# Last layer's router rows stored and spread before the stacks of head groups two to four

## The chip, the cores and the metric
The kernel runs on all 8 cores of one Trainium2 chip, each core with its own copy of the program. The metric is the device time of the slowest core in microseconds; a lower one is better.

## The reference
Four layers, each of the form x = x + mixer(layernorm(x)) * silu(ffn(layernorm(x))), on x of 4 batches x 1024 tokens x 128. The mixers are a selective scan (layer 0), linear attention (1), softmax attention (2) and causal softmax attention with rotary features (3); the feed-forward parts are mixtures of experts. What matters here is the last layer:

```python
q = gelu(concat(q_c, q_r)); k = gelu(concat(k_c, k_r))      # 16 heads of 8
scores = einsum('bhqd,bhkd->bhqk', q, k) / sqrt(8), causal
out = einsum('bhqk,bhkd->bhqd', softmax(scores), v) @ wo + bo
...
scores = softmax(xt @ gate_w.T)                             # 8 experts
topk_w, topk_i = top_k(scores, 2)
combine = (one_hot(topk_i, 8) * topk_w[..., None]).sum(axis=1)
a = silu(einsum('nd,edf->enf', xt, gate_k)) * einsum('nd,edf->enf', xt, up_k)
y = einsum('end,ne->nd', einsum('enf,efd->end', a, down_k), combine)
shared = silu(xt @ sh_gate) * (xt @ sh_up) @ sh_down
```

## The kernel before
Two cores share a batch: in the last layer each takes the 512 queries of its half (QT = 4 tiles of 128) against all 1024 keys. Activations lie as features x tokens in SBUF.

`project_rotary` makes queries and keys, splits each into three bf16 parts (`Split`), stores these in DRAM (`scratch3q`, `scratch3k`, L1812) and loads the first *stack*. A stack (`Stacks`, L1820) is the operand of one group of four heads (GH = 4, NG = 4 groups): 3 loads of queries (L1838, 96 KB each, 24 rows) and 9 loads of keys (L1847, 64 KB each, 8 rows). The router's combine weights are made there too.

`attend` (L2179) then runs the attention and, beside it, the experts of the same layer (`Experts`, L1661), in an order made by `attention_order` (L2111) that all engines follow. A *find* computes a tile of scores on PE (L2312) whose maximum over the keys DVE takes (L2403, L2408); when a head is complete, POOL splits the maxima into three bf16 parts (`split_maxima`, L2272 to L2277), PE turns them (L2303) and POOL moves them into the stack (L2285). Scores (L2327), exponentials and sums follow a whole group later. A *gate* step of the side experts is two products of one block on PE (L1703), tanh on ACT (L1727), two products on DVE (e_sg L1741, e_prod L1750), and two steps later (LAG = 2) the down product on PE (L1718), which adds into `side.acc`. The last layer has 34 blocks, of which the first two are the shared expert. From the third on POOL weighs a block first (L1771, `Experts.gpsimd`): e_hid = e_prod * wide. `wide` holds the router's row of each expert, spread over 128 partitions. It comes about so: after the first two finds PE turns the weights (L1532), ACT copies the rows to SBUF (L1547), SP stores them to the DRAM table (`sync_store`, L1487, 16 KB), waits until this has landed and loads each of the 8 rows into all 128 partitions (`spread`, L1496, 8 transfers of 256 KB). POOL waits for all eight ahead of the third block:

```python
if k == self.shared:
    self.router.wait_wide(pool)
```

The experts' weights come in groups of four blocks (`Experts.load`, L1693, 768 KB each). Two groups are loaded in `project_rotary`, the other seven (the last has 384 KB) at the end of SP's queue ahead of the results; PE waits for a group at its first block, so for the third group at the ninth gate step. PE waits for a stack at the first find of its group (`stacks.loaded`), for the second stack at the fifth head.

SP issues these transfers in the order in which they are written. Its part of `attend` is the place of the change.

Of the kernel before, what the change touches and what calls it, by code (L numbers as in the profile page):

```python
# [97 lines left out]
def load(eng, sem, pairs):  # L98

    for dst, src in pairs:  # L100
        eng.dma_start(dst, src).then_inc(sem, 16)
# [2077 lines left out]
def attend(nc, io, tag, vst, stacks, num, den, causal, router, side, scale=1.0, queries=L, accs=None, lead=LEAD_PLAIN):  # L2179
# [4 lines left out]
    chunks, NG = queries // CH, NH // GH  # L2184
# [15 lines left out]
    with stage(nc, "a" + tag) as (sb, ps, sem):  # L2200
# [37 lines left out]
        with nc.Block() as block:  # L2238
            @block.sync
            def _(sp):  # L2240
                def store(it):
                    qc, hg = divmod(it, NG)
                    sp.wait_ge(acc_read, it + 1)
                    for hh in range(GH):
                        row = (hg * GH + hh) * HD
                        for i, dst in enumerate((num, den)):
                            sp.dma_start(dst[row:row + HD, qc * CH:(qc + 1) * CH],
                                         accs[32 * hh + HD * i:32 * hh + HD * (i + 1), it % 2, :]
                                         ).then_inc(acc_out[it % 2], 16)

                if causal:
                    load(sp, hide_in, [(hide[:, :], io["hide"])])
                    load(sp, mask_in, [(mask[:, :, :], io["mask"])])
                stacks.load(sp, 1)
                router.sync_store(sp)
                for hg in range(2, NG):
                    stacks.load(sp, hg)
                router.spread(sp)
                side.load(sp, EARLY_PARTS, len(side.w_in))
                for e in order:  # L2260
                    if e[0] == "sum" and e[2] == KT - 1:
                        store(e[1])
                for i in range(2):
                    sp.wait_ge(acc_out[i], STORES * (NPASS // 2))
# [544 lines left out]
```

## Time and profile before

| what | us |
|---|---|
| median of 3 runs | 1196.32 (1189.95 to 1197.93) |
| the profiled execution | 1206.24 |
| its span, core 6, first to last instruction | 1204.1 |
| spans of cores 0 to 7 | 1177.7, 1192.7, 1177.2, 1190.9, 1186.0, 1181.4, 1204.1, 1203.7 |
| last layer's attention on core 6 | 998.8 to about 1192 |
| busy on core 6: PE, DVE, ACT, POOL | 1042.8, 705.9, 511.2, 269.6 |

The profile is of one execution; its time is above the median of the runs, and differences are read within it. A timeline row is: start, duration, engine, line, operation, output<-input, shapes, count, and in brackets the idle time of the engine just before it and what ended it. SPq and POOLq are queues of transfers: their duration is that of the issue alone. Rows with a count merge neighbours of one kind, so their duration runs from the first start to the last end.

### The profile page before, as it was taken

How to read it: one execution, taken by the hardware profiler on the slowest of the kernel's cores; microseconds unless marked ns; L12 is line 12 of the kernel's file. 1: busy time of each engine (PE TensorE's matmuls, PEld its weight loads, DVE VectorE, ACT ScalarE, POOL GpSimd, SP SyncE). 2: the span in 40 equal slices, each digit the busy share in tenths (PEclk: the TensorE clock that was granted, in tenths of full speed). 3: DMA queues.
4: the chain of work that ended last, by engine and by line, in shares of the span. 5: the costliest groups of instructions: out<-in, count | busy, mean ns of one | idle time of the engine just before them, and what ended most of it. 6: DMA issues, size and time to landing. Idle time of an engine off the chain costs nothing. (4 is left out here: it accounts for less than half of the span.)

```text
span 1204.1 us, 12620 instructions; the slowest of 8 cores (1177.2 to 1204.1 us)
## 1 busy us (share of the span) xinstructions
PE 1042.8 (87%) x4002; PEld 419.8 (35%) x4002; DVE 705.9 (59%) x1215; ACT 511.2 (42%) x879; POOL 269.6 (22%) x409
## 2 busy tenths in 40 slices
PE   7787887898999999999995639999999676799995
PEld 4322222455333444344444112333332142244432
DVE  3788999575233333333334637888896275577723
ACT  4365666412224333433324015666666441144451
POOL 0345776400000000000000112323222010443431
PEclk8887999977887999999998558999999887899997
DMA  4301000301500000000005860000000056500000
GB/s 121 73 0 28 0 1 0 121 3 69 180 1 0 1 0 1 1 1 1 1 0 125 140 143 1 5 6 6 7 6 7 8 148 178 198 1 6 6 5 16
DMA packets 20986, 48.65 MB, mean 40 GB/s; under 512 B 8497, under 2 KB 11306, under 8 KB 18546
## 3 DMA queue, kind: packets, MB, share of 16 engines
q1 hardware_dynamic: 19384, 47.68, 15.3%
q8 instruction: 32, 0.52, 0.2%
q0 software_dynamic: 1536, 0.16, 0.1%
q14 instruction: 34, 0.28, 0.1%
HBM read 42.93 MB, written 3.16 MB: 38 GB/s over the span
## 5 line engine op out<-in xcount | busy, mean ns | idle before, releaser
L2368 ACT ACTIVATE a_prob<-a_score 128x512 f32<-128x512 f32 (+3 forms) x384 | 182.7, 546 | 117.2 <-PE a_score L2327 78.6
L1376 DVE TENSOR_TENSOR f_hid<-f_pw,f_sg 128x512 f32<-128x512 f32 x160 | 106.9, 689 | 211.7 <-PE f_pw L1224 106.8
L2408 DVE TENSOR_REDUCE a_mx<-a_ring 128x1 f32<-128x512 f32 x288 | 186.1, 683 | 56.4 <-PE a_ring L2312 54.6
L1317 ACT ACTIVATE f_sg<-f_pg 128x512 f32<-128x512 f32 x162 | 96.2, 597 | 200.3 <-PE f_pg L1264 200.3
L2312 PE MATMUL a_ring<-e_kst,e_qst 72*128 72x512 bf16 x352 | 138.7, 408 | 30.8 <-DMA e_qst<-scratch2q 18.9
L2327 PE MATMUL a_score<-e_qst,e_kst 75*128 75x512 bf16 (+3 forms) x384 | 132.8, 361 | 23.6 <-DMA e_qst<-a_mrow 18.5
L1233 PE MATMUL f_acc<-f_hid,f_late 128*128 128x512 f32 x216 | 115.1, 617 | 0.0
L1264 PE MATMUL f_pg<-xn,f_late 128*128 128x512 f32 x216 | 113.2, 606 | 1.9 <-ACT f_sg L1317 1.9
L1866 POOL MEMSET vst<- 128x2048 f32 x2 | 3.6, 1804 | 421.9 <-POOLq L64 421.9
L2344 PE MATMUL a_acc<-a_prob,vst 128*32 128x512 f32 (+3 forms) x768 | 93.7, 561 | 0.0
L1771 POOL TENSOR_TENSOR e_hid<-e_prod,wide 128x512 f32<-128x512 f32 x48 | 60.9, 1271 | 116.6 <-DVE e_prod L1750 90.1
L2312 PEld LDWEIGHTS a_ring<-e_kst,e_qst 72*128 72x128 bf16 x352 | 35.1, 100 | 140.0 <-DVE a_mx L2408 67.8
L1741 DVE SCALAR_TENSOR_TENSOR e_sg<-e_th,a_ring 128x512 f32<-128x512 f32 x50 | 34.4, 688 | 82.9 <-ACT e_th L1727 82.9
L743 POOL TENSOR_TENSOR ms_hc<-ms_hs,ms_c_sb 128x1024 f32<-128x1024 f32 x31 | 73.1, 2358 | 33.1 <-DVE ms_hs L766 33.1
L1727 ACT ACTIVATE e_th<-a_ring 128x512 f32<-128x512 f32 x50 | 29.9, 597 | 113.3 <-PE a_ring L1703 112.1
L1703 PE MATMUL a_ring<-xn_own,e_w 128*128 128x512 f32 x136 | 68.1, 625 | 1.9 <-DVE a_mx L2403 1.2
L1233 PE MATMUL f_acc<-f_hid,e_early 128*128 128x512 f32 x108 | 62.8, 666 | 1.8 <-DVE f_hid L1376 1.8
L1264 PE MATMUL f_pg<-xn,e_early 128*128 128x512 f32 x108 | 61.2, 652 | 2.5 <-ACT f_sg L1317 2.5
L659 PE MATMUL ms_p_y<-ms_hc,ident 128*128 128x512 f32 x124 | 60.5, 610 | 3.0 <-POOL ms_hc L743 2.2
L2327 PEld LDWEIGHTS a_score<-e_qst,e_kst 75*128 75x128 bf16 x384 | 37.2, 98 | 71.0 <-ACT a_prob L2368 21.5
L1264 PEld LDWEIGHTS f_pg<-xn,f_late 128*128 128x128 f32 x216 | 41.9, 194 | 55.7 <-issue 47.4
L710 ACT ACTIVATE ms_decay<-delta,a_neg 128x512 f32<-128x512 f32 x64 | 43.9, 687 | 39.8 <-DVE ms_hs L766 39.8
(357 smaller groups left out, 1428.4 us busy)
## 6 DMA issues: line engine op xcount, KB each, us to landing
e_w<-in_e_w SPq DMA_DIRECT2D x10, 768.0 KB, 11.4
f_late<-in_e_w SPq DMA_DIRECT2D x6, 1152.0 KB, 16.0
wide<-table SPq DMA_DIRECT2D x24, 256.0 KB, 14.0
e_early<-in_e_w SPq DMA_DIRECT2D x3, 1152.0 KB, 12.7
e_kst<-scratch2k SPq DMA_DIRECT2D x36, 64.0 KB
e_qst<-scratch2q SPq DMA_DIRECT2D x12, 192.0 KB
e_kst<-scratch3k SPq DMA_DIRECT2D x36, 64.0 KB
wide<-table SPq DMA_DIRECT2D x16, 128.0 KB, 4.4
```

What stands on the lines that cost most here:

```text
L743: pool.tensor_tensor(hc[:, m % BUF, :], hs[:, m % BUF, :], c_sb[:, m % 2, :], ALU.mult).then_inc(hc_ready, 1)
L1233: pe.matmul(acc[:, :], weight(r, 1), hid[:, k % BUF, :], start=(r == 0), stop=(r == NB - 1)).then_inc(down_mm, 1)
L1264: pe.matmul(pg[:, k % 2, :], weight(r, 0), cut(xn, c), start=True, stop=True).then_inc(gate_mm, 1)
L1317: act.activation(sg[:, k % BUF, :], pg[:, k % 2, :], ACT.Silu).then_inc(sg_ready, 1)
L1376: dve.tensor_tensor(hid[:, k % BUF, :], pw[:, r % QUAD, :], sg[:, k % BUF, :], ALU.mult).then_inc(hid_ready, 1)
L1703: pe.matmul(ring.bank(entry), self.w[:, r, i, :], self.xn[:, c * CH:(c + 1) * CH], start=True, stop=True).then_inc(ring.filled, 1)
L1771: pool.tensor_tensor(self.hid[:, k % 2, :], self.prod[:, k % 2, :], self.wide[:, (r - self.shared) // self.repeat, c * CH:(c + 1) * CH], A ...
L2312: mm = pe.matmul(slot[:, 0:k1 - k0], qst[0:ROWS, h, q0:q0 + P], kst[0:ROWS, h, k0:k1], start=True, stop=True)
L2327: mm = pe.matmul(slot[:, 0:CH - lo], kst[:, h, g * P:(g + 1) * P], qst[:, h, qc * CH + lo:(qc + 1) * CH], start=True, stop=True)
L2344: mm = pe.matmul(acc[32 * hh:32 * hh + 32, lo:CH], vst[:, g, h0 + hh, :], prob[:, g % 2, hh, lo:CH], start=(g == 0), stop=(g == KT - 1), s ...
L2368: act.activation(prob[:, g % 2, hh, lows[g]:CH], score[:, n % NSC, 0:CH - lows[g]], ACT.Exp, scale=scale).then_inc(prob_ready, 1)
L2408: dve.tensor_reduce(mx[:, hh, qt, half:half + 1], slot[:, 0:k1 - k0], AX.X, ALU.max).then_inc(ring.emptied, 1)
```

## The change
For the last layer (the causal one) SP's order becomes: hide and mask tables, row store, wait for its landing, spread, stacks of groups two, three and four, expert weights. For layer 2, which is not causal, the order stays. No other engine's instructions change.

```diff
                 if causal:
                     load(sp, hide_in, [(hide[:, :], io["hide"])])
                     load(sp, mask_in, [(mask[:, :, :], io["mask"])])
-                stacks.load(sp, 1)
-                router.sync_store(sp)
-                for hg in range(2, NG):
-                    stacks.load(sp, hg)
-                router.spread(sp)
+                if causal:
+                    router.sync_store(sp)
+                    router.spread(sp)
+                    for hg in range(1, NG):
+                        stacks.load(sp, hg)
+                else:
+                    stacks.load(sp, 1)
+                    router.sync_store(sp)
+                    for hg in range(2, NG):
+                        stacks.load(sp, hg)
+                    router.spread(sp)
                 side.load(sp, EARLY_PARTS, len(side.w_in))
```

SP's queue at the start of the last layer's attention, before (`table` and `wide` are the router's table and its spread rows, `e_qst` and `e_kst` a stack's queries and keys, `e_w` the experts' weights):

```order
L101 DMA a_hide<-in_hide 128x512
L101 DMA a_mask<-in_mask 128x256
L1838 DMA e_qst<-scratch3q 24x2048 x3
L1847 DMA e_kst<-scratch3k 8x4096 x9
L1487 DMA table<-wide 8x512
L1838 DMA e_qst<-scratch3q 24x2048 x3
L1847 DMA e_kst<-scratch3k 8x4096 x9
L1838 DMA e_qst<-scratch3q 24x2048 x3
L1847 DMA e_kst<-scratch3k 8x4096 x9
L1496 DMA wide<-table 128x512 x8
L1693 DMA e_w<-in_e_w 128x1536 x6
L1693 DMA e_w<-in_e_w 128x768
```

The same queue with the change:

```order
L101 DMA a_hide<-in_hide 128x512
L101 DMA a_mask<-in_mask 128x256
L1487 DMA table<-wide 8x512
L1496 DMA wide<-table 128x512 x8
L1838 DMA e_qst<-scratch3q 24x2048 x3
L1847 DMA e_kst<-scratch3k 8x4096 x9
L1838 DMA e_qst<-scratch3q 24x2048 x3
L1847 DMA e_kst<-scratch3k 8x4096 x9
L1838 DMA e_qst<-scratch3q 24x2048 x3
L1847 DMA e_kst<-scratch3k 8x4096 x9
L1693 DMA e_w<-in_e_w 128x1536 x6
L1693 DMA e_w<-in_e_w 128x768
```

The store and the spread moved up by 12 and 36 transfers; the first stack shown moved back by 9, the other two by 8 each, and the weights stand where they stood.

POOL's instructions at the same place, the same before and with the change (`a_neg` to `a_mparts` are the split maxima of the second head, `e_hid` the first two weighed blocks):

```order
L2285 DMA e_qst<-a_mrow 3x4x128
L2272 TENSOR_SCALAR a_neg<-a_mxf 128x4
L2273 CAST a_mparts<-a_neg 128x4
L2274 TENSOR_TENSOR a_nrest<-a_neg,a_mparts 128x4
L2276 CAST a_mparts<-a_nrest 128x4
L2277 TENSOR_TENSOR a_mparts<-a_nrest,a_mparts 128x4
L1771 TENSOR_TENSOR e_hid<-e_prod,wide 128x512 x2
L2285 DMA e_qst<-a_mrow 3x4x128
```

Nothing moved here: the first e_hid, which waits for the spread, stands behind the second head's maxima.

## Rows read from the trace of the kernel before

**Rows 1.** Spans of the cores and mean granted TensorE clock, three of eight.
```profile
core 1: 1192.7 us, clock 0.922
...
core 6: 1204.1 us, clock 0.903
core 7: 1203.7 us, clock 0.903
```

**Rows 2.** Timeline of PE on core 6, last layer's attention.
```profile
1022.96 1.95 PE L1703 MATMUL a_ring<-xn_own,e_w 128*128 128x512 f32 x4 [0.29 <-DVE a_mx L2403]
1030.15 2.07 PE L1718 MATMUL a_e_acc<-e_hid,e_w 128*128 128x512 f32 x2 [5.24 <-POOL e_hid L1771]
...
1036.20 1.02 PE L1718 MATMUL a_e_acc<-e_hid,e_w 128*128 128x512 f32 x2
...
1043.13 1.02 PE L1718 MATMUL a_e_acc<-e_hid,e_w 128*128 128x512 f32 x2
...
1045.50 1.95 PE L1703 MATMUL a_ring<-xn_own,e_w 128*128 128x512 f32 x4 [0.37 <-DVE a_mx L2408]
1047.29 1.02 PE L1718 MATMUL a_e_acc<-e_hid,e_w 128*128 128x512 f32 x2
```

**Rows 3.** Timeline of POOL on core 6, around the first weighed block.
```profile
1023.81 0.20 POOL L2277 TENSOR_TENSOR a_mparts<-a_nrest,a_mparts 128x4 bf16<-128x4 f32 x1
1028.84 2.49 POOL L1771 TENSOR_TENSOR e_hid<-e_prod,wide 128x512 f32<-128x512 f32 x2 [4.83 <-DMA wide<-table]
```

**Rows 4.** Windows, core 6: length, busy PE PEld DVE ACT POOL, clock, DMA share, GB/s.
```profile
1012.00:1014.00 2.00, 1.47 (x5) 0.33 (x3) 1.29 (x4) 0.60 (x1) 0.52 (x3) 1.00 0.54 135
...
1030.00:1032.00 2.00, 1.85 (x2) 0.65 (x3) 0.69 (x1) 0.00 (x0) 1.32 (x2) 0.50 1.02 310
```

**Rows 5.** Timeline of SP's queue on core 6.
```profile
1005.81 0.26 SPq L1487 DMA_DIRECT2D table<-wide  x1
1006.11 1.11 SPq L1838 DMA_DIRECT2D e_qst<-scratch3q  x3
...
1010.31 1.11 SPq L1838 DMA_DIRECT2D e_qst<-scratch3q  x3
...
1014.90 4.41 SPq L1496 DMA_DIRECT2D wide<-table  x8
```

**Rows 6.** Timeline of SP's queue on core 6, store and spread of the first layer.
```profile
45.96 0.33 SPq L1487 DMA_DIRECT2D table<-wide  x1
47.88 7.28 SPq L1496 DMA_DIRECT2D wide<-table  x16
```

**Rows 7.** Core 6, by tile: spread; then landings of spread, late weights, early weights.
```profile
L1496 SPq DMA_DIRECT2D wide<-table x8: 320/427/738, 1014.9 to 1018.6; - x8
...
DMA to landing us min/median/max: 6.4/7.4/10.2
...
DMA to landing us min/median/max: 11.4/16.2/20.1
...
DMA to landing us min/median/max: 7.2/8.0/8.7
```

**Rows 8.** Timeline of core 7: SP's queue, POOL, PE's ninth gate step.
```profile
1001.42 0.26 SPq L1487 DMA_DIRECT2D table<-wide  x1
1001.73 1.34 SPq L1838 DMA_DIRECT2D e_qst<-scratch3q  x3
...
1007.28 1.34 SPq L1838 DMA_DIRECT2D e_qst<-scratch3q  x3
...
1028.37 2.49 POOL L1771 TENSOR_TENSOR e_hid<-e_prod,wide 128x512 f32<-128x512 f32 x2 [6.98 <-DMA wide<-table]
...
1045.01 1.95 PE L1703 MATMUL a_ring<-xn_own,e_w 128*128 128x512 f32 x4 [0.37 <-DVE a_mx L2408]
```

**Rows 9.** Timeline of core 1: SP's queue and POOL.
```profile
1000.72 4.03 SPq L1496 DMA_DIRECT2D wide<-table  x8
...
1018.19 2.48 POOL L1771 TENSOR_TENSOR e_hid<-e_prod,wide 128x512 f32<-128x512 f32 x2 [9.05 <-DMA wide<-table]
```

## The prediction
> **What bounds the kernel now.** I read the spans of the cores first: cores 6 and 7 end last, at 1204.1 and 1203.7 us, and the next, core 1, is 11.4 us shorter [rows 1]. So core 6 sets the time, with core 7 right behind, and I read these two. The change touches only the last layer's attention, which begins at about 998 us on core 6. There the timeline of PE shows one long hole: the gate and up products of the fifth block of the side experts (L1703) end at 1024.91, and the next instruction, the down product of the third block (L1718, the first that reads e_hid), starts at 1030.15 after 5.24 us of idle time, released by POOL [rows 2]. POOL in turn has written the last of the split maxima at 1024.01 (1023.81 + 0.20) and then waits 4.83 us for the DMA wide<-table, until 1028.84 [rows 3]. So the chain is: spread lands, POOL multiplies (1.27 us), PE goes on. The windows say what comes after: PE's granted clock is 1.00 in the window 1012 to 1014 and 0.50 in the window 1030 to 1032, which is the level of 1.2 GHz [rows 4]. The spread is late because of where it stands in SP's queue: the row store is issued at 1005.81, right behind it come two stacks of 12 transfers each (1006.11 to 1014.86), and only then the eight transfers of the spread, 1014.90 to 1019.31 [rows 5].
>
> **Part 1: the spread moves ahead.** Removed from between store and spread: the 24 transfers of stacks 3 and 4, 8.7 us of SP's issuing [rows 5]. Stack 2, which stood ahead of the store, moves behind too, but the store was not waiting for it: SP sat idle for the rows. What is late next for the spread is the landing of the store, for which SP waits. In the last layer that wait isn't visible, since 24 transfers covered it. The nearest row is the same pair in the first layer with nothing between: store issued at 45.96, spread at 47.88, so 1.92 us [rows 6]. The bound from below is the store's own issue (0.26 us), from above the 8.7 us that a weights' load of 48 times its size took to land [rows 7]; I take 1.92, since only the hide and mask tables are in flight ahead of the store. The spread is then issued from 1007.73 to 1012.14, 7.2 us earlier.
>
> When does it land? Before, the first of its eight transfers took 6.4 us and the last, issued at 1018.6, 10.2 us, so that all were in by 1028.8, which is where POOL starts [rows 7]. From first issue to last landing that is 13.9 us, with two stacks still draining in front. With the same 13.9 us, 1007.73 becomes 1021.7, with the drain in front gone it is earlier. POOL is free at 1024.01 at the earliest, as the split maxima of the second head stand ahead of the multiplication. Both cases therefore end alike: the wait for the DMA goes, and what is late next is POOL's own order. POOL multiplies from 1024.01, PE starts the down product at about 1025.3 instead of 1030.15: **4.8 us** on core 6. On core 7 the same: store at 1001.42, spread from 1003.3, even with the 15.4 us it took before (1012.93 to 1028.37) in by 1018.8, POOL free at 1021.39, so its 6.98 us of waiting go [rows 8].
>
> **Part 2: the clock.** After the hole PE runs at half clock. From the down product that ends the hole (1030.15) to the next one (1036.20) it takes 6.05 us; the same set (a down product, a turn, three tiles, gate and up) from 1043.13 to 1047.29 takes 4.16 us at full clock [rows 2]. If the hole is gone the clock has no reason to fall there: it was 1.00 in the busy stretch before [rows 4]. That gives another **1.9 us** on core 6 and as much on core 7 (bounds: 0 if the clock falls anyway, 3.0 if all of the 6.05 us halved; I take the pair's 1.9).
>
> **Part 3: what moves back.** The three stacks and the seven expert-weight transfers are issued later. A stack costs SP 4.20 us on core 6 (1006.11 to 1010.31) and 5.55 us on core 7 (1001.73 to 1007.28) [rows 5, 8]. After the spread (1012.2) that gives 1012.2 to 1024.8 for the stacks on core 6 and weights from 1024.8 instead of 1019.35, 5.4 us later. On core 7 the spread ends at about 1007.3, the stacks at 1023.9, and the weights start there instead of 1016.88, 7 us later.
> Stack 2 is wanted by the first tile of the fifth head, just ahead of the ninth gate product, so at about 1045 before and 1038 after; it is issued by 1016.4, and with the longest landing of any row here, 20.1 us, it is in by 1036.5: it costs nothing. Stacks 3 and 4 belong to later passes.
> The weights are the place to watch. The third group of four blocks is wanted by the ninth gate product: 1045.50 on core 6, which becomes 1045.5 - 4.8 - 1.9 = 1038.8 [rows 2]. Their landing took 11.4 us for the first, with 2 MB of spread in front, and 20.1 us for the last; with nothing in front, ahead of the attention, two of them took 7.2 to 8.7 us [rows 7]. From 1024.8 that is 1032 to 1036.2, so 2.6 us or more are left: cost 0. On core 7 the product at 1045.01 becomes 1036.1, and weights issued at 1023.9 land from 1031.1 on; with the 11.4 us, at 1035.3. If they were late by a microsecond or two there, core 7 has it to spare, since it ends 0.4 us earlier and gains 2.2 us more.
>
> **The sum.** 4.8 + 1.9 = 6.7 us on core 6: 1204.1 becomes 1197.4; core 7 gains 8.9 us and comes to 1194.8; core 1 stays far below. Core 6 still sets the end. The profiled execution took 1206.24 us, 2.1 us around its span, and would take 1199.5. It lies 9.9 us above the median of the runs shown, 1196.32; the difference carried over to the median gives 1189.6 us, 0.6% less. About 1% (12 us) is what a measurement of this kernel can tell from no change.
>
> **Rivals.**
> - *The spread lands little sooner.* On core 1 it took 17.5 us from first issue (1000.72) to POOL's start (1018.19) [rows 9]. The transfers read one 16 KB table 128 times and could be slow whatever stands ahead of them. With 17.5 us core 6 would have it at 1025.2, POOL would still wait 1.2 us, and with the clock kept the gain is 5.5 us: 1190.8. If the clock falls as well, 3.6 us: 1192.7. For it speaks that row; against it, that core 1 had two stacks in front.
> - *The stacks drain slowly and hold up the weights.* While only stacks were moving, the window shows a DMA share of 0.54 and 135 GB/s [rows 4]. If that is all that stack transfers can move, three in a row (3 x 864 KB = 2.59 MB) need 19 us behind a spread that lands near 1020, and the first weights are in at 1041, 2 us for themselves counted: PE waits 2.2 us at the ninth gate and the gain is 4.5 us, 1191.8. For it: the share is low although work is queued. Against: SP issues a stack in 4.2 us, and this may be all that limits the rate. The Trainium skill, "DMA: Bandwidth & Descriptors", section "Why a DMA increments its semaphore by 16 and not by 1", speaks for this rival: a copy is split over at most 16 engines, over so many as divide its outermost dimension, and these are the lowest-numbered ones. By that the stacks' keys (8 rows) load 8 engines of 16, and the weights, which need all, find those 8 behind. The share of 0.54 agrees; that the weights suffer no row here shows.
> - *Slower: the weights come late for the ninth gate.* Place: PE's wait for the third group. It eats the whole gain when the first weights land later than 1038.8 + 6.7 = 1045.5, 20.7 us after their issue; beyond it each microsecond is one lost. With 24 us it is 1048.8 and the kernel takes 3.3 us more: 1199.6. For it: 20.1 us was seen, for the last of seven. Against: that one had six in front, and the first had 11.4.
> - *Nothing moves* because the store is the slow part, for whose landing the spread waits: 1196.3. It would have to take over 9 us; the first layer shows 1.92 [rows 6].
>
> **Chances.** Forecast (wait gone, clock kept, weights in time) 0.70; the spread only partly earlier 0.11; weights held up by the stacks, the rival that the skill's rule speaks for, 0.08; nothing moves 0.04; weights so late that it is slower 0.07. The three runs before spread over 8 us, so a gain of 6.7 us may be read as over 12 us in perhaps 0.14 of cases, and the late weights as over 12 us of loss hardly ever; that gives faster by over 1% 0.14, within 1% 0.82, slower by over 1% 0.04. The range goes from 1182 (the gain of 9 us that core 7 has, and the runs' spread) to 1197.5 (nothing gained).
>
> **What would show it.** Right: SP issues the spread about 2 us behind the store; POOL's wait for wide<-table is gone on core 6; the first down product that reads e_hid starts within 2 us of the fifth gate's end; PE's clock is 1.00 in the 6 us behind it; no wait of PE for e_w at the ninth gate or for a stack at the fifth head. Wrong: a POOL wait for the spread of over 2 us, a PE wait for e_w or e_kst, the clock at 0.50 after 1025, or core 6 shorter by under 3 us up to the first scores.

## The result, and the profile after

With the change the kernel takes 1185.28 us, median of 12 runs (1183.31 to 1207.13), against 1197.35 for the kernel before, also 12 runs (1189.95 to 1282.94): a ratio of 0.9921 with a 95% interval of 0.9900 to 0.9942. In some executions the cores of half the chip are granted a lower clock and take longer; the ratio and its interval leave these out, the medians don't. By the ratio it is 9.4 us less, where 6.7 us were forecast; both are under the 12 us that the forecast took as the least that can be told from no change, though the interval excludes 1. The profiled execution took 1183.94 us.

Cores of the changed kernel, spans and mean granted clock, those that answer to [rows 1] and the one that ends last:

```profile
core 1: 1176.0 us, clock 0.931
...
core 5: 1181.8 us, clock 0.927
core 6: 1180.9 us, clock 0.927
core 7: 1172.1 us, clock 0.930
```

Cores 6 and 7 no longer stand apart. They are 23 and 32 us shorter than in [rows 1], far more than the place of the change can give: in [rows 1] their clock was 0.903, now it is 0.927 and 0.930. Most of what set them apart before was lost long ahead of the change. Windows of core 6 and of core 2 in the kernel before, with the columns of [rows 4]:

```profile
300.00:400.00 100.00, 98.14 (x210) 37.20 (x210) 31.75 (x49) 32.21 (x51) 0.00 (x0) 0.81 0.17 58
```

```profile
300.00:400.00 100.00, 96.27 (x256) 38.70 (x255) 38.34 (x59) 37.12 (x60) 0.00 (x0) 1.00 0.08 26
```

PE is busy for over 96 us of these 100 on both cores, at a clock of 0.81 on core 6 and 1.00 on core 2, and core 6 gets through 210 matmul rows where core 2 gets through 256. Core 6 came to layer 2's row store 24.7 us later than core 2 (674.1 against 649.4 us). So two profiled executions must not be subtracted by their spans here; the comparison has to be made inside the stage.

The changed kernel has six lines more in front of `attend`'s later ones, so L2409 is L2403 of before and L2283 is L2277. PE on core 6, changed kernel, timeline, to be read against [rows 2]:

```profile
1002.87 1.95 PE L1703 MATMUL a_ring<-xn_own,e_w 128*128 128x512 f32 x4 [0.29 <-DVE a_mx L2409]
1005.19 1.12 PE L1718 MATMUL a_e_acc<-e_hid,e_w 128*128 128x512 f32 x2 [0.37 <-POOL e_hid L1771]
...
1008.96 1.02 PE L1718 MATMUL a_e_acc<-e_hid,e_w 128*128 128x512 f32 x2
...
1015.89 1.02 PE L1718 MATMUL a_e_acc<-e_hid,e_w 128*128 128x512 f32 x2
...
1020.68 2.82 PE L1703 MATMUL a_ring<-xn_own,e_w 128*128 128x512 f32 x4 [2.79 <-DMA e_w<-in_e_w]
1023.29 1.92 PE L1718 MATMUL a_e_acc<-e_hid,e_w 128*128 128x512 f32 x2
```

The hole of 5.24 us is now 0.37 us, and from the down product behind it to the next it takes 3.77 us (1005.19 to 1008.96) where it took 6.05. But there is a new hole: 2.79 us ahead of the ninth gate product, for the third group of weights. POOL on core 6, changed kernel, timeline, against [rows 3]:

```profile
1003.72 0.20 POOL L2283 TENSOR_TENSOR a_mparts<-a_nrest,a_mparts 128x4 bf16<-128x4 f32 x1
1003.87 2.50 POOL L1771 TENSOR_TENSOR e_hid<-e_prod,wide 128x512 f32<-128x512 f32 x2
```

There is no bracket behind the second row: POOL goes straight from the split maxima to the weighed block. SP's queue on core 6, changed kernel, against [rows 5]:

```profile
983.75 0.29 SPq L1487 DMA_DIRECT2D table<-wide  x1
985.22 4.61 SPq L1496 DMA_DIRECT2D wide<-table  x8
989.87 1.27 SPq L1838 DMA_DIRECT2D e_qst<-scratch3q  x3
...
994.51 1.11 SPq L1838 DMA_DIRECT2D e_qst<-scratch3q  x3
...
998.71 1.11 SPq L1838 DMA_DIRECT2D e_qst<-scratch3q  x3
...
1003.22 6.14 SPq L1693 DMA_DIRECT2D e_w<-in_e_w  x7
```

The spread follows the store by 1.47 us instead of 9.09, and the weights follow it by 19.47 us (1003.22 - 983.75) instead of 13.5 (1019.35 in the forecast's working less 1005.81). Core 6, changed kernel, by tile: landings of the spread, then of the weights issued at 1003.22, against [rows 7]:

```profile
DMA to landing us min/median/max: 4.9/5.8/8.7
...
DMA to landing us min/median/max: 17.4/21.0/23.5
```

The fastest of the weights' transfers took 17.4 us: 1003.22 + 17.4 is 1020.6, which is where PE's wait ends. The windows of core 6 show what the DMA engines did meanwhile, with the columns of [rows 4]:

```profile
1006.00:1010.00 4.00, 3.89 (x12) 1.73 (x11) 3.07 (x10) 0.60 (x1) 2.79 (x6) 1.00 1.00 215
1018.00:1020.00 2.00, 0.00 (x0) 0.00 (x0) 1.39 (x6) 0.00 (x0) 0.76 (x3) 1.00 1.01 390
1022.00:1024.00 2.00, 2.00 (x3) 0.68 (x2) 1.16 (x2) 0.44 (x1) 0.08 (x1) 0.50 0.94 371
```

Just behind their issue the DMA engines are all busy (1.00) but move only 215 GB/s; from 1018 the same share moves 390. In the last row, behind the new hole, PE's clock is 0.50.

**Stage by stage, all cores.** What the change can touch lies between the issue of the row store and the first transfer of results on the same core. In us, one profiled execution each:

| | c0 | c1 | c2 | c3 | c4 | c5 | c6 | c7 | mean |
|---|---|---|---|---|---|---|---|---|---|
| before | 192.15 | 198.96 | 194.76 | 199.31 | 191.99 | 193.45 | 193.50 | 197.43 | 195.2 |
| changed | 186.08 | 186.33 | 186.00 | 186.36 | 188.32 | 188.33 | 192.38 | 188.36 | 187.8 |
| PE's idle ahead of the first e_hid product, before | 4.11 | 9.45 | 5.51 | 11.17 | 2.68 | 4.84 | 5.24 | 7.40 | 6.3 |
| first to second such product, before | 6.02 | 5.30 | 5.24 | 6.01 | 5.08 | 6.34 | 6.05 | 6.01 | 5.8 |

After the change the third line reads 0.37 us and the fourth 3.77 us on every core, within 0.01 us. On the odd cores the two lines give 7.85 + 2.15 = 10.0 us in the mean, against a measured mean of 9.9. One by one they account for the gain of cores 0, 3, 4 and 7 within 0.2 us (6.0, 13.0, 3.6 and 9.3 us by the lines, 6.1, 13.0, 3.7 and 9.1 measured).

The other four differ by something that the change has no part in: the third gate step, which stands ahead of the hole, runs at full clock in one profile and at half clock in another (on core 2 3.68 us before, 1.98 after). This moves the fifth gate step, the last ahead of the hole, from about 17 to about 19 us behind the store or back. Cores 1 and 2 had the slow one before and not after, and gained 2.0 and 2.2 us more than the lines give (12.6 for 10.6, 8.8 for 6.6). Core 5 had it only after, and gained 1.9 us less (5.1 for 7.0). So in the mean of the odd cores two such differences cancel. Core 6 had it only after too: of its 7.2 us by the lines, 2.0 went so and 4.1 by the wait for the weights, and 1.1 us of gain are left.

The worst core shows the size of the hole. Core 3, kernel before, timeline of PE:

```profile
1003.83 1.95 PE L1703 MATMUL a_ring<-xn_own,e_w 128*128 128x512 f32 x4 [0.29 <-DVE a_mx L2403]
1016.95 2.07 PE L1718 MATMUL a_e_acc<-e_hid,e_w 128*128 128x512 f32 x2 [11.17 <-POOL e_hid L1771]
...
1022.96 1.02 PE L1718 MATMUL a_e_acc<-e_hid,e_w 128*128 128x512 f32 x2
```

Core 3, changed kernel, the same rows:

```profile
1006.79 1.95 PE L1703 MATMUL a_ring<-xn_own,e_w 128*128 128x512 f32 x4 [0.29 <-DVE a_mx L2409]
1009.12 1.12 PE L1718 MATMUL a_e_acc<-e_hid,e_w 128*128 128x512 f32 x2 [0.37 <-POOL e_hid L1771]
...
1012.89 1.02 PE L1718 MATMUL a_e_acc<-e_hid,e_w 128*128 128x512 f32 x2
```

From gate product to second e_hid product it took 19.1 us before and takes 6.1 us now.

**Which cores set the time.** Each run lists the span of every core. I took the executions in which every core had a clock of 0.915 or more. Of the kernel before there are 11 such on one chip, median 1195.2 us, and the core that ended last had an odd number in all 11. Median spans there: even cores 1175.6 to 1180.5, odd cores 1186.4 to 1191.0. Of the changed kernel there are 9 among its 12 runs above, median 1184.9 us: even 1171.5 to 1178.1, odd 1177.7 to 1179.9; an odd core ended last in seven, core 2 in one, and in one cores 5 and 6 together. So before the change the odd cores set the time. By the means of these medians they lost 9.7 us and the even ones 4.2, and the kernel lost 9.4. In the profiled execution of before core 6 came last because of its clock, as shown above.

### The profile page after: what moved, and what is told of

Same layout as the page of the kernel before. It is cut to its first block and busy times, and to the rows that moved or that the text cites. A ratio compares the mean times of both kernels' runs of the same rounds, so it can differ in the third digit from the quotient of the medians.

```text
span 1181.8 us, 12620 instructions; the slowest of 8 cores (1167.0 to 1181.8 us)
## 1 busy us (share of the span) xinstructions
PE 1020.6 (86%) x4002; PEld 410.3 (35%) x4002; DVE 706.8 (60%) x1215; ACT 511.1 (43%) x879; POOL 269.6 (23%) x409
## 5 line engine op out<-in xcount | busy, mean ns | idle before, releaser
L2414 DVE TENSOR_REDUCE a_mx<-a_ring 128x1 f32<-128x512 f32 x288 | 186.0, 682 | 56.9 <-PE a_ring L2318 54.9
L1317 ACT ACTIVATE f_sg<-f_pg 128x512 f32<-128x512 f32 x162 | 96.3, 597 | 188.4 <-PE f_pg L1264 188.3
L2333 PE MATMUL a_score<-e_qst,e_kst 75*128 75x512 bf16 (+3 forms) x384 | 132.8, 361 | 24.6 <-DMA e_qst<-a_mrow 19.5
L2333 PEld LDWEIGHTS a_score<-e_qst,e_kst 75*128 75x128 bf16 x384 | 37.2, 98 | 72.3 <-ACT a_prob L2374 21.5
L1264 PE MATMUL f_pg<-xn,e_early 128*128 128x512 f32 x108 | 55.8, 599 | 3.0 <-ACT f_sg L1317 3.0
L1233 PE MATMUL f_acc<-f_hid,e_early 128*128 128x512 f32 x108 | 56.6, 605 | 0.2 <-DVE f_hid L1376 0.2
```

Of the source, the lines that this page charges most:

```text
L1233: pe.matmul(acc[:, :], weight(r, 1), hid[:, k % BUF, :], start=(r == 0), stop=(r == NB - 1)).then_inc(down_mm, 1)
L1264: pe.matmul(pg[:, k % 2, :], weight(r, 0), cut(xn, c), start=True, stop=True).then_inc(gate_mm, 1)
L1317: act.activation(sg[:, k % BUF, :], pg[:, k % 2, :], ACT.Silu).then_inc(sg_ready, 1)
L2333: mm = pe.matmul(slot[:, 0:CH - lo], kst[:, h, g * P:(g + 1) * P], qst[:, h, qc * CH + lo:(qc + 1) * CH], start=True, stop=True)
L2414: dve.tensor_reduce(mx[:, hh, qt, half:half + 1], slot[:, 0:k1 - k0], AX.X, ALU.max).then_inc(ring.emptied, 1)
```

## The experiments

Twelve runs, of ten kernels, were made on three chips, with the kernel before beside them on each. Each table row: median and ratio to the kernel before on that chip (95% interval), then from one profiled execution the stage as above (range over cores), and POOL's wait for the spread or PE's for weights in it.

| kernel | median us | ratio (interval) | stage us | waits |
|---|---|---|---|---|
| r_after | 1202.55 | 0.9967 (0.9888 to 1.0045) | 186.1 to 190.8 | weights on c3 1.6, c4 3.3 |
| w_first | 1200.60 | 0.9964 (0.9907 to 1.0022) | 186.3 to 188.3 on six cores | none |
| s2_first | 1189.07 | 0.9940 (0.9900 to 0.9980) | 186.3 to 188.5 | none |
| fill | 1199.23 | 0.9998 (0.9964 to 1.0033) | 191.4 to 197.5 | spread, on every core |
| s2_between | 1206.77 | 0.9890 (0.9833 to 0.9947) | 186.0 to 188.3 | weights c2 0.6, c5 0.4 |
| l2_s2 | 1197.78 | 0.9820 (0.9772 to 0.9868) | 186.1 to 190.8 | weights c0 3.5, c3 0.8, c4 1.3 |
| l2_all | 1206.59 | 0.9913 (0.9879 to 0.9948) | 186.4 to 195.4 | weights c0 2.2, c1 3.2, c2 5.7, c4 1.2, c6 1.2 |
| both | 1198.43 | 0.9817 (0.9758 to 0.9875) | 186.2 to 188.5 | spread c1 1.3 |
| s23_between | 1217.30 | 1.0011 (0.9965 to 1.0057) | 192.3 to 197.1 | spread, 3.4 to 8.1 on every core |
| r_after2 | 1206.79 | 0.9873 (0.9820 to 0.9926) | 186.2 to 192.9 | weights c2 3.3, c7 0.8 |
| both2 | 1195.21 | 0.9798 (0.9732 to 0.9864) | 186.0 to 188.4 | weights c1 1.0 |
| both_w | 1196.78 | 0.9793 (0.9743 to 0.9844) | 186.4 to 188.6 | none |

The kernel before took 1209.18, 1215.60 and 1219.90 us on the three chips (rows 1 to 4, 5 to 8 and 9 to 12). The rest of the spread within 186 to 188.5 us is the third gate step, of 1.98 us on some cores and 2.7 to 3.7 on others (PE at half clock there), in kernels of either kind.

### The change again, beside other kernels (r_after, r_after2)

No edit.

> The changed kernel once more, as the base of this chip. Theory A (the gain is the end of POOL's wait for the spread plus the clock that fell behind it): 0.990 to 0.994 of before; from the row store to the first output 186 to 189 us on cores where PE has no wait for the experts' weights, and 2.8 to 6 us more on a core where it has one. Theory B (part of the gain is chance of the profiled runs, slower earlier layers): 0.997 or more.

> The changed kernel once more as the base of this chip: 0.990 to 0.994 of before, an odd core slowest in most runs; the odd cores 9 to 10 us below their spans of before, the even ones 5 to 7.

Both show the stage as in the first profile: no wait for the spread anywhere, 188.0 us in the mean in the first and 187.8 in the second. The ratios are 0.9967 and 0.9873, one above and one below the 0.990 to 0.994 expected; the first interval is wide and holds both 1 and 0.9921, so it settles nothing by itself. In the executions of the first chip with every core at 0.915 or more, as counted above, the changed kernel took 1184.3 and 1187.2 us and the kernel before 1195.2 in the median of 11. Weights are waited for on two cores in each, and not on the same ones: the wait seen on core 6 isn't core 6's own.

### One stack between store and spread (s2_between), two stacks (s23_between), one ahead of the store (s2_first)

```diff
                     router.sync_store(sp)
+                    stacks.load(sp, 1)
                     router.spread(sp)
-                    for hg in range(1, NG):
+                    for hg in range(2, NG):
```

> The changed kernel with the second group's stack between the row store and the spread, so that SP's wait for the store is covered but the spread is issued 4.2 us (even cores) or 5.5 us (odd cores) behind the store instead of 1.5. If POOL's wait is set by the landing of the last spread transfer (theory A), the landing moves from about 11.5 to 13.5 us behind the store to 15 to 18; POOL is free some 20 us behind it, so that there is no wait of POOL or one under 1 us, and the stage takes what the changed kernel takes, 186 to 189 us from row store to output. Rival (any transfer ahead of the spread brings the wait back): a POOL wait of 2 us and more on the odd cores.

```diff
                     router.sync_store(sp)
+                    for hg in range(1, NG - 1):
+                        stacks.load(sp, hg)
                     router.spread(sp)
-                    for hg in range(1, NG):
-                        stacks.load(sp, hg)
+                    stacks.load(sp, NG - 1)
```

> The changed kernel with two stacks (24 transfers) between the row store and the spread again, the third behind it. The landing of the spread behind the store was 11.7 to 14.2 us with nothing between (changed kernel), 16.6 to 18.4 us with one stack, 21.7 to 29.1 us before; POOL is free 18 to 20 us behind the store. Theory A: landing at 21 to 26 us, POOL waits 2 to 7 us on every core, PE's clock falls behind a hole of that size, and the stage from row store to output is back at 191 to 198 us: most of the gain is gone although the second stack has moved. Rival (the second stack ahead of the store was what hurt): waits under 1 us, 186 to 189 us.

```diff
+                    stacks.load(sp, 1)
                     router.sync_store(sp)
                     router.spread(sp)
-                    for hg in range(1, NG):
+                    for hg in range(2, NG):
```

> The changed kernel with the second group's stack ahead of the store again, as before; only the third and fourth stand behind the spread. Theory A: within 1 us of the changed kernel (0.990 to 0.995 of before), since POOL does not wait for the spread either way and the weights are issued 0 to 4 us earlier. Rival C (the second stack ahead of the store held up the spread): POOL waits for the spread 2 us or more on some cores and a third to a half of the gain is gone.

Core 1 with two stacks between (s23_between), timeline of SP's queue, POOL and PE:

```profile
1006.60 0.29 SPq L1487 DMA_DIRECT2D table<-wide  x1
...
1018.51 3.70 SPq L1496 DMA_DIRECT2D wide<-table  x8
...
1032.90 2.49 POOL L1771 TENSOR_TENSOR e_hid<-e_prod,wide 128x512 f32<-128x512 f32 x2 [8.11 <-DMA wide<-table]
...
1034.21 2.07 PE L1718 MATMUL a_e_acc<-e_hid,e_w 128*128 128x512 f32 x2 [8.51 <-POOL e_hid L1771]
```

Core 1 with one stack between (s2_between), the same view:

```profile
1005.95 0.29 SPq L1487 DMA_DIRECT2D table<-wide  x1
...
1012.13 4.44 SPq L1496 DMA_DIRECT2D wide<-table  x8
...
1025.85 2.50 POOL L1771 TENSOR_TENSOR e_hid<-e_prod,wide 128x512 f32<-128x512 f32 x2
```

With nothing, one stack or two stacks between store and spread this is a series of doses. POOL is free 18.0 to 20.2 us behind the store in the kernel before. The spread has landed by 11.7 to 14.2 us behind it with no stack between (the changed kernel; 11.1 to 16.0 in its two repeats), by 16.5 to 18.4 with one, and by 21.5 to 26.9 with two (21.6 to 29.1 in the kernel before). So one stack still fits, and two do not; with two the whole gain is gone (1.0011), though the second stack is loaded behind the store there as in the changed kernel. What counts is when the spread is in, against POOL's 18 to 20 us.

With stack 2 ahead of the store (s2_first) the stage is the same as in the changed kernel, and PE waits for weights nowhere. But it isn't free for the spread: the store of 16 KB now has a stack in front, SP issues the spread 4.2 to 7.2 us behind the store instead of 1.5, and it has landed by 15.0 to 18.0 us, about as with the stack between. In the kernel `both`, which has this order too, core 1 issued it 8.0 us behind the store and POOL waited 1.3 us. So moving stack 2 behind the store did bring the spread in sooner, by nearly 4 us in the mean, and the time didn't need it.

### The third group of weights right behind the spread (w_first)

```diff
                     router.spread(sp)
+                    side.load(sp, EARLY_PARTS, EARLY_PARTS + 1)
                     for hg in range(1, NG):
                         stacks.load(sp, hg)
...
-                side.load(sp, EARLY_PARTS, len(side.w_in))
+                side.load(sp, EARLY_PARTS + (1 if causal else 0), len(side.w_in))
```

> The changed kernel with the third group of expert weights loaded right behind the spread, ahead of the stacks. Theory A: PE's wait for e_w at the ninth gate (2.8 us on core 6 of the changed kernel, with the clock at 0.50 behind it) is gone on every core, no core takes more than 189 us from row store to output, and the time is 0 to 3 us below the changed kernel. Rival (the stacks are what is short): the stack of the fifth head comes late instead, PE waits for it, and the time is 1 to 4 us above.

No core waits for weights, and cores 2 to 7 take 186.3 to 188.3 us for the stage; core 6, at 192.38 in the first profile of the changed kernel, is at 186.25, which is 4.1 us for the weights and 2.0 for the third gate step. (Cores 0 and 1 ran at a clock of 0.81 for about 130 us of this profile, and their 205 us say nothing.) That supports the account of the 4.1 us, though the wait also comes and goes without any edit (c3 and c4 in r_after, c2 and c7 in r_after2), so one profile is weak evidence by itself. Over the whole kernel, nothing: 1185.2 us in the median of 3 executions counted as above, where the changed kernel has 1184.3 and 1187.2.

### The clock alone (fill)

The spread stays late, as before, but PE gets 20 small products (40 rows in the trace) to do in the hole. They go into a tile of scores that is written anew later; nothing is left out.

```diff
     def tensor(self, pe, ring, k, between=None):
...
         j = k - self.LAG
+        if between is not None:
+            between()
...
+                        fill = causal and e[1] == side.shared + side.LAG
-                        side.tensor(pe, ring, e[1])
+                        side.tensor(pe, ring, e[1], (lambda: keep_clock(pe, score[:, 0, :], io["sb_ident"], 20)) if fill else None)
```

> The kernel before, with 20 products of 128 columns on PE (into a score bank that is not yet used) ahead of the first down product that waits for POOL, so that PE is not idle in the hole; their results are overwritten. It asks for the clock alone. Theory A: the hole stays, but the granted clock stays at 1.00 behind it, the next down product follows 4.1 to 4.4 us after the first instead of 6.05, and a core whose hole was over 4.5 us gains 1.5 to 2 us: 0.998 to 0.999 of before. Rival (the clock behind the hole costs nothing, as DVE is the limit there): the distance stays above 5.5 us, 1.000.

Core 0 with the fillers, timeline of PE, where the fillers reach the end of the hole (L1720 is L1718 of before):

```profile
1001.99 4.63 PE L107 MATMUL a_score<-ident 128*128 128x128 f32 x40
1007.63 1.13 PE L1720 MATMUL a_e_acc<-e_hid,e_w 128*128 128x512 f32 x2 [1.02 <-POOL e_hid L1773]
...
1011.40 1.02 PE L1720 MATMUL a_e_acc<-e_hid,e_w 128*128 128x512 f32 x2
```

Core 3 in the same execution, where they don't:

```profile
1003.61 4.63 PE L107 MATMUL a_score<-ident 128*128 128x128 f32 x40
1011.43 2.08 PE L1720 MATMUL a_e_acc<-e_hid,e_w 128*128 128x512 f32 x2 [3.19 <-POOL e_hid L1773]
...
1017.94 1.02 PE L1720 MATMUL a_e_acc<-e_hid,e_w 128*128 128x512 f32 x2
```

On cores 0, 2, 4, 6 and 7 the next product comes after 3.66 to 3.77 us, as in the changed kernel; on cores 1, 3 and 5, idle for another 2.8 to 4.9 us behind the fillers, after 5.1 to 6.5. POOL waits for the spread on all eight. So the lost 2 us behind the hole are the clock's and nothing of the landing's. The distance is shorter than the 4.1 to 4.4 us expected. The total doesn't separate from that of the kernel before (0.9998), as the hole is still there on every core and three of the four odd cores, which set the time, still lost 1.3 to 2.7 us behind it.

fill keeps the order of before, so it also shows how far one profile of the hole can be trusted: POOL waits 4.6 to 8.9 us for the spread on the odd cores, 6.9 in the mean, where the first profile has 7.8, and 1.2 to 5.1 on the even ones, 3.2 against 4.0.

### The same in layer 2 (l2_s2, l2_all, both, both2, both_w)

Layer 2's spread stands behind two stacks too. In the changed kernel POOL waits there for 17.8 to 22.4 us, and PE for the maxima that POOL should have moved meanwhile. l2_s2 gives layer 2 the order stack 2, store, spread, stacks 3 and 4; l2_all the order that the change gives the last layer; both and both2 (one kernel, run twice) the first of these to both layers:

```diff
-                if causal:
...
-                else:
-                    stacks.load(sp, 1)
-                    router.sync_store(sp)
-                    for hg in range(2, NG):
-                        stacks.load(sp, hg)
-                    router.spread(sp)
+                stacks.load(sp, 1)
+                router.sync_store(sp)
+                router.spread(sp)
+                for hg in range(2, NG):
+                    stacks.load(sp, hg)
```

both_w adds the last layer's third group of weights right behind its spread, as in w_first.

> The changed kernel with the same kind of edit in layer 2, where POOL waits 18 to 22 us for the spread before: second group's stack, store, spread, third and fourth stack. Theory A (what POOL waits for is the place of the spread in SP's queue): POOL's wait there falls to 8 to 13 us, PE's wait for the maxima's rows (15.7 to 18.2 us) by as much, and the kernel takes 6 to 11 us less than the changed one. Rival (there the 4 MB of the spread fill the DMA engines themselves): the wait falls by under 3 us, or PE waits for the third stack, and the time is within 3 us of the changed kernel.

> The changed kernel with its very order in layer 2 too: store, spread, then all three stacks. The second stack is wanted there at the fifth head, about 25 us behind the first tile, and stands behind 4 MB. Theory A: PE waits for e_kst or e_qst of the second stack, 3 to 12 us; the gain of the other order is lost in part, so this takes 0 to 8 us more than the order with the second stack first. Rival: the stack comes in time and both are alike within 1 us.

> One order in both layers: second stack, store, spread, third and fourth stack, weights. Both single edits add up: the time of the changed kernel with layer 2's edit, within 2 us; no PE wait for the experts' weights in the last layer on any core.

> Second stack, store, spread, the other stacks, weights, in both layers. 0.980 to 0.984 of before, so 8 to 12 us below the changed kernel; POOL's wait in layer 2 at 0 to 7 us against 18 to 22.

> The same with the third group of expert weights of the last layer right behind the spread. Theory A: no wait of PE for the weights on any core; as the order before it has next to none either, within 1 us of it.

Waits in the window 600 to 780 of the changed kernel, core 6 (total, times, longest, in us):

```profile
POOL e_hid L1771 <- DMA wide<-table: 21.0, 1, 21.0
...
PE a_score L2333 <- DMA e_qst<-a_mrow: 18.1, 2, 16.4
```

The same window of both2, core 7:

```profile
POOL e_hid L1771 <- DMA wide<-table: 6.1, 1, 6.1
...
PE a_score L2327 <- DMA e_qst<-a_mrow: 10.0, 1, 10.0
```

And of l2_all, core 6:

```profile
PE a_ring L2317 <- DMA e_kst<-scratch2k: 15.6, 1, 15.6
...
PE a_score L2332 <- DMA e_qst<-a_mrow: 7.1, 1, 7.1
```

Where the second stack stays in front, POOL's wait falls to between nothing and 6.7 us (8 to 13 were expected of l2_s2, 0 to 7 of both2), and PE's wait for the maxima from 15.0 to 19.5 us to between 6.9 and 12.0. Layer 2, from the load of its ones rows to the first load of the next layer's weights, takes 318.8 us in the changed kernel and 318.5 in the kernel before (means over the cores), 309.8 in l2_s2, 310.6 and 309.8 in both and both2, 310.4 in both_w: about 9 us. Without an edit of layer 2 it took 317.0 to 321.5 us in the other profiles, so the gain is 7 to 11 us by these. In l2_all it takes 319.6: POOL's wait is gone as well, but PE waits 14.3 to 17.5 us for the second stack, more than the 3 to 12 I had allowed. In layer 2 the second stack can't be moved behind the spread without this loss; in the last layer, where PE waits for it on no core, it can.

both2 stands at 0.9798 (0.9732 to 0.9864) where the changed kernel has 0.9873 on the same chip, 1195.21 against 1206.79 us in the median. The two intervals overlap a little, but all four runs with this order in layer 2 stand at 0.9793 to 0.9820, under every other kernel here, and layer 2 shows where it comes from. The early weights of both_w add nothing to it that can be measured (1196.78 against 1195.21 us).

## Why the forecast came out as it did

**What bounds the kernel, and the stall: right in kind.** The chain was the one named, spread, POOL, PE. Moving the spread ahead took out the whole wait on every core, its distance from the store fell to 1.47 or 1.55 us (forecast 1.92), and POOL's own order came next. The second stack cost nothing, as forecast, though the remark that the store wasn't waiting for it holds for the store's issue alone: with that stack in front the store took some 3 to 6 us longer to let SP go on (s2_first). The series of doses shows the cause: one stack between keeps the gain, two undo it.

**The step that failed: "Core 6 still sets the end", and with it the 4.8 us.** The term was taken from the core that ended last in one execution. That core was long because of its clock in earlier layers (0.81 from 300 to 400 us), and not because of this stage: its stage took 193.50 us, under the mean of 195.2. Its hole of 5.24 us was one of the smaller; those of the odd cores, which set the time in ordinary executions, were 4.84 to 11.17 us, 8.2 in the mean. [Rows 8] and [rows 9] had two of them, with POOL's waits at 6.98 and 9.05 us, and I used the second only to doubt the landing. With the odd cores' mean the term is 7.85 us; with the clock's 2.15 us that makes 10.0 where 9.4 was measured. In part it is luck that 6.7 came so near: on core 6 itself, from which it was sized, the stage of the profile gained 1.1 us.

Why the odd cores had the longer hole: SP issues the stacks more slowly there. Three query loads took 1.34 us on core 7 and 1.11 us on core 6, a whole stack 5.55 and 4.20 us [rows 5, 8], so two stacks put the spread 11.5 to 11.9 us behind the store instead of 8.7 to 9.1. That is 2.8 of the 3.8 us by which the odd cores' holes were longer in the mean (8.2 against 4.4); the rest is the landing, which took from 10.8 to 17.4 us behind the first issue. Why SP is slower there wasn't tried.

**The clock: 1.9 us forecast, 2.3 us on core 6, 2.15 us on the odd cores.** The reference pair of 4.16 us [rows 2] was too long: the same two products behind the hole are 3.77 us apart at full clock. That the loss is the clock's, fill shows.

**The weights, "cost 0": missed on single cores.** PE's wait for e_w on core 6 is one of the forecast's own signs of being wrong. The forecast had them wanted 33.0 us behind the store on core 6 and landed by 26 to 30; they were wanted at about 34 and came at 36.9. The issue time was right (19.5 us behind the store, forecast 19.0). The landing, 17.4 us for the fastest, was not: it was sized with weights that had no stacks in front, or with the 11.4 us of the old order. On the other seven cores the first weights were in 29.4 to 32.3 us behind the store and wanted at 32.2 to 34.5, with 0.2 to 3.8 us to spare, so there was little room anywhere. Core 6 lost 4.1 us by the wait: beside core 3's timeline, 2.4 us at the wait (4.79 us from 1015.89 to the gate product, against 2.37 there) and 1.7 us at the half clock behind it (6.15 us to the next gate product, against 4.49). The other 2.0 us by which its stage was longer than core 3's are the third gate step's, ahead of the wait.

So the rival with stacks that drain slowly and hold up the weights did occur, near the 2.2 us of waiting that it named, on no core or up to five in a profile (0.4 to 5.7 us in the table). Of the 16 such waits in these profiles 10 were on even cores, which end some 4 us ahead of the odd ones in the changed kernel; that this is why the time hardly shows them is argued from the spans, and w_first, without such a wait, was no faster. While stacks and weights were mixed the DMA engines moved 215 GB/s at a share of 1.00, against 390 once the weights were alone. By the Trainium skill ("DMA: Bandwidth & Descriptors", section "Why a DMA increments its semaphore by 16 and not by 1") a copy is split over at most 16 engines, as many as divide its outermost dimension. The two rates are compatible with that, but no row here tells one engine from another and keys in another shape weren't tried, so that their 8 rows are the cause is argued and not shown. Why the wait comes on one core and not on another, with the same order, stays open.

**The other rivals.** "The spread lands little sooner" fell: with no stack in front it was in by 11.7 to 14.2 us behind the store on every core (up to 16.4 in the other profiles of this order), always ahead of POOL. "Nothing moves" fell with the 1.47 us. "Slower, late weights" needed a landing of more than 20.7 us for the first; 17.6 was the longest first one in the three profiles of the changed kernel, though l2_all, with the same order in the last layer, had one of 20.3 on core 2.

**The total** came out 2.7 us better than forecast: one term was too small (the hole), one slightly too small (the clock), and one that was left out at 0 (the weights) hardly reaches the time. The sign and the chain held; the size of the stall was read on the wrong core, and the weights' landing was too short.

## What to carry to other kernels

In a program on eight cores, read a stall on all of them and size its removal by the cores that end last in ordinary executions, which the spans of the timed runs tell; the slowest core of one profile may be slow for another reason. Behind a wait in a queue, put first what is waited for soonest, and count issue time for it: one stack of twelve transfers had room here, two had not. Look at what moves back as well: the transfers behind may lose the slack that they had. And look for the same order in the other layers: the same move in layer 2 was worth about 9 us more, if the second stack stayed in front.

## What the runs showed of the hardware

- SP's issue of the same transfers took 1.34 us on cores 1, 3, 5 and 7 and 1.11 us on cores 0, 2, 4 and 6 for three query loads, and 5.55 against 4.2 us for twelve transfers of a stack.
- A store of 16 KB with only the tables in front let SP go on after 1.5 us; with a stack of twelve transfers in front SP waited 4.2 to 7.2 us (s2_first).
- On core 6 a DMA share of 1.00 moved 215 GB/s while stacks and weights were mixed and 390 GB/s with the weights alone; the first weights took 17.4 us to land there and 8.8 and 9.1 us on cores 5 and 3 of the same execution.
- The kernel before took 1195.2 us (median of those 11 executions) where every core was granted 0.915 or more, and 1215.6 us on a chip whose cores were mostly granted about 0.885; so ratios are taken on one chip only.
- Behind 4.84 us of idle PE (core 5, kernel before) the granted clock was 0.50, the level of 1.2 GHz; with small products in the hole, up to 1.02 us before its end, it was 1.00 (core 0, fill). Windows of these two, the kernel before and fill:

```profile
1008.00:1010.00 2.00, 2.00 (x6) 0.40 (x4) 0.56 (x3) 0.00 (x0) 0.24 (x1) 0.50 1.04 366
```

```profile
1008.00:1010.00 2.00, 1.89 (x7) 0.70 (x6) 1.49 (x6) 0.00 (x0) 1.04 (x2) 1.00 1.00 335
```
